# Last value group of the attention heads projected in two halves, other release points of output-weight units, three gather buffers

### What does this kernel compute?

```python
def recurrent(x):                                 # xn = layer norm of the input
    q, k, v = split(x @ w_qkv);  q, k = xpos(q), xpos(k)      # 16 heads of 128
    y = (q k^T * 128**-0.5 * decay_mask) v;  y = group_norm(y)
    return (silu(x @ w_g) * y) @ w_proj

def ffn(x):                                       # every token goes one of three ways
    d = argmax(x @ w_router.T)
    out0 = x + simple_bias
    out1 = x + x @ w_down.T @ w_up.T
    # transformer layer: keys and values from all tokens, causal, 16 heads of 128
    n = layer_norm(x);  q, k, v = n @ wq.T, n @ wk.T, n @ wv.T
    z = x + softmax(mask(q k^T / sqrt(128))) v @ wo.T
    out2 = z + gelu(layer_norm(z) @ w_ff1.T) @ w_ff2.T
    return where(d == 0, out0, where(d == 1, out1, out2))

out = x + recurrent(xn) * silu(ffn(xn))           # x: 4 x 2048 x 2048
```

### What does the change do?

- The last value group (heads 12 to 15) is split: group 3 is now columns 0 to 255 (heads 12, 13), projected beside heads 8 to 11 over all key tiles; a new group 4, columns 256 to 511 (heads 14, 15), is projected beside heads 12 and 13, half of the key tiles each. Both use the same weight units and the same buffer `vg[1]`. The units' slots, and what is guarded by the end of the projection, now wait for group 4. On even cores group 4 uses only PSUM banks 0 and 1.
- The output-weight units `PJ` (from the third quarter on) and the first `FQ` units are let go at other points of the projection: unit q of a quarter after about q/8 of the row tiles of the quarter before, instead of about q/4, rounded up.
- The odd cores get a third gather buffer `xg2`; gathers and transposes rotate over three, and each gather's place in GpSimd's order follows.

```diff
--- before.py
+++ after.py
@@ -51,6 +51,7 @@
     return [(o, min(w, total - o)) for o in range(0, total, w)]
 
 QN = 6
+XG = ["xg0", "xg1", "yo1", "yo2"]
 
 
 class Role:
@@ -70,6 +71,7 @@
         self.range_of = [r for r, (t, n, _, _) in enumerate(self.ranges) for _ in range(n)]
         self.NCH = own // 2
         self.by_range = 12 if left else 8
+        self.rows = 3 if left else 2
         self.plan()
 
     def plan(self):
@@ -162,6 +164,10 @@
                 a, m = h * NCH + cc, (h + 1) * NP + cc
                 self.at_sc[m], self.at_av[m + 1], self.at_e2[m + 2] = a, a, a
 
+    def values(self, g):
+
+        return (g, 0, 512) if g < 3 else (3, (g - 3) * 256, 256)
+
     def plan_ffn(self):
         nk = len(self.all_ch)
         split = [0, 3, 6, 8, 10] if self.L == 0 else [0, 5, 10, 14, 16]
@@ -190,7 +196,8 @@
         ph = [prep(0, [("FV", 0, t) for t in range(self.TT)])]
         for h in range(H):
             g = h // 4 + 1
-            fv = [("FV", g, t) for t in range(split[h % 4], split[h % 4 + 1])] if g < 4 else []
+            at = split if g < 4 else [0, self.TT // 2, self.TT, self.TT, self.TT]
+            fv = [("FV", g, t) for t in range(at[h % 4], at[h % 4 + 1])]
             ph.append(prep(h + 1, fv) if h + 1 < H else [])
         self.fpieces = [x for p in ph for x in p]
         self.fidx = {x: m for m, x in enumerate(self.fpieces)}
@@ -200,7 +207,8 @@
         self.pbank, self.pprev, last = [], [], {}
         ended, held = [0, 1, 6], set(self.inside.values())
         for m, x in enumerate(self.fpieces):
-            banks = (0, 1) if x[0] != "FV" and x[1] > self.late else (0, 1, 6)
+            last_heads = x[1] > self.late if x[0] != "FV" else x[1] == 4 and self.late < H
+            banks = (0, 1) if last_heads else (0, 1, 6)
             bank = next(k for k in ended if k in banks)
             self.pbank.append(bank)
             self.pprev.append(last.get(bank))
@@ -228,7 +236,8 @@
         self.loose = []
         for h in range(H):
             big = [x for x in ph[h + 1] if x[0] in ("FK", "FV")]
-            wide = [self.all_ch[x[2]][1] if x[0] == "FK" else 512 for x in big for _ in range(4)]
+            wide = [self.all_ch[x[2]][1] if x[0] == "FK" else self.values(x[1])[2]
+                    for x in big for _ in range(4)]
             T = sum(wide)
             late = 3 if big and big[-1][0] == "FK" else 0
             for i in range(self.TL):
@@ -388,7 +397,7 @@
                 if g % 2:
                     self.guard[len(un)] = ("early", 9 + q)
                 add(("FV", g, q), U_FV + g * 4 + q, 9 + q if g % 2 else vs[q],
-                    ("fp", self.fidx[("FV", g, TT - 1)]))
+                    ("fp", self.fidx[("FV", g if g < 3 else 4, TT - 1)]))
 
         def fk(h):
             add(("FK", h), U_FK + h, kk[h % 4], ("fp", self.fidx[("FK", h, len(self.all_ch) - 1)]))
@@ -465,8 +474,8 @@
         ex.setdefault(after(self.pidx[("R1",)]), []).append(("wup",))
         for st in range(self.OT):
             m = self.pidx[("R2", self.range_of[st])]
-            if st >= 2:
-                m = max(m, self.pidx[("TS", st - 2, 1)])
+            if st >= self.rows:
+                m = max(m, self.pidx[("TS", st - self.rows, 1)])
             ex.setdefault(after(m), []).append(("slot", st))
         self.extra = ex
 
@@ -668,6 +677,7 @@
         self.mw = [m.new(f"mw{i}", [P, P], BF16) for i in range(4)]
         self.m1 = m.new("m1", [P, P], BF16)
         self.xg = [m.new(f"xg{i}", [P, C], BF16) for i in range(2)]
+        self.xg += [m.new(f"xg{i}", [P, C], BF16) for i in range(2, r.rows)]
         m.top = z1
         self.stg = m.new("stg", [P, C], F32)
         m.top = z1
@@ -1276,10 +1286,11 @@
                                   start=(ct == 0), stop=(ct == CT - 1))
             else:
                 st, hf = x[1], x[2]
-                pe.wait_ge(s["xg%d" % (st % 2)], c.at("xg%d" % (st % 2), st))
+                xg = XG[st % r.rows]
+                pe.wait_ge(s[xg], c.at(xg, ("g", st)))
                 for k in range(8):
                     i = pe.transpose(self.bf(m % 3)[:, k * P:(k + 1) * P],
-                                     b.xg[st % 2][:, (hf * 8 + k) * P:(hf * 8 + k + 1) * P], eye)
+                                     b.xg[st % r.rows][:, (hf * 8 + k) * P:(hf * 8 + k + 1) * P], eye)
             i.then_inc(s["pc"], c.up("pc", m))
             if m in r.at_sc:
                 self.pe_scores(pe, r.at_sc[m], eye)
@@ -1930,8 +1941,9 @@
                     pe.wait_ge(s[self.wsem(w)], c.at(self.wsem(w), w))
                     c0, cw = r.all_ch[x[2]]
                 else:
+                    vg, v0, vw = r.values(x[1])
                     for q in range(4):
-                        w = ("FV", x[1], q)
+                        w = ("FV", vg, q)
                         pe.wait_ge(s[self.wsem(w)], c.at(self.wsem(w), w))
                 for ct in range(CT):
                     if kind == "FK":
@@ -1939,9 +1951,9 @@
                         i = pe.matmul(ps[:, 0:cw], wt[:, ct * P:(ct + 1) * P], b.xn[:, ct, c0:c0 + cw],
                                       start=(ct == 0), stop=(ct == CT - 1))
                     else:
-                        wt = b.ring[self.slot(("FV", x[1], ct // 4))]
-                        i = pe.matmul(ps[:], b.xn[:, ct, x[2] * P:(x[2] + 1) * P],
-                                      wt[:, (ct % 4) * 512:(ct % 4) * 512 + 512],
+                        wt = b.ring[self.slot(("FV", vg, ct // 4))]
+                        i = pe.matmul(ps[:, 0:vw], b.xn[:, ct, x[2] * P:(x[2] + 1) * P],
+                                      wt[:, (ct % 4) * 512 + v0:(ct % 4) * 512 + v0 + vw],
                                       start=(ct == 0), stop=(ct == CT - 1))
                     if ct == CT - 1:
                         i.then_inc(s["fp"], c.up("fp", m))
@@ -2051,8 +2063,8 @@
         if j == 0:
             if g >= 2:
                 pe.wait_ge(s["cx"], c.at("cx", g - 2))
-            if k == 0 and h % 4 == 0:
-                pe.wait_ge(s["fve"], c.at("fve", r.fidx[("FV", h // 4, r.TT - 1)]))
+            if k == 0 and h in (0, 4, 8, 12, 14):
+                pe.wait_ge(s["fve"], c.at("fve", r.fidx[("FV", h // 4 + (h == 14), r.TT - 1)]))
         p = self.width(b.pb[ti % r.npb][:, 0:cw], k)
         i = pe.matmul(self.width(b.ps[4 + g % 2][:, 0:cw], k),
                       b.vg[(h // 4) % 2][:, j, (h % 4) * P:(h % 4 + 1) * P], p,
@@ -2236,9 +2248,11 @@
                                       ).then_inc(s["q2"], c.up("q2", ("k", m)))
             elif x[0] == "FV":
                 g, t = x[1], x[2]
-                if g >= 2 and t == 0:
+                if g in (2, 3) and t == 0:
                     dve.wait_ge(s["fa"], c.at("fa", 4 * (g - 1) * r.TL - 1))
-                dve.tensor_copy(b.vg[g % 2][:, t, :], ps[:]).then_inc(s["fve"], c.up("fve", m))
+                vg, v0, vw = r.values(g)
+                dve.tensor_copy(b.vg[vg % 2][:, t, v0:v0 + vw], ps[:, 0:vw]
+                                ).then_inc(s["fve"], c.up("fve", m))
             elif x[0] == "KN":
                 h, ch = x[1], x[2]
                 cw = r.all_ch[ch][1]
@@ -2593,7 +2607,7 @@
             if key[0] == "PJ" and key[1] >= 2 or key[0] == "FQ" and key[1] < 4:
                 p, q = key[1:] if key[0] == "PJ" else (4, key[1])
                 if q:
-                    n = (p - 1) * r.OT + (q * r.OT + 3) // 4 - 1
+                    n = (p - 1) * r.OT + q * r.OT // 8 - 1
                     pool.wait_ge(s["pj"], c.at("pj", n))
             for j in r.halve.get(key, []):
                 x = r.halved[j]
@@ -2637,7 +2651,7 @@
                 pool.wait_ge(s["fq"], c.at("fq", H * r.NR - 1))
         elif kind == "fp":
             pool.wait_ge(s["fp"], c.at("fp", r.fidx[("FK", H - 1, len(r.all_ch) - 1)]))
-            pool.wait_ge(s["fp"], c.at("fp", r.fidx[("FV", 3, r.TT - 1)]))
+            pool.wait_ge(s["fp"], c.at("fp", r.fidx[("FV", 4, r.TT - 1)]))
         else:
             pool.wait_ge(s["cx"], c.at("cx", H * r.NR - 1))
 
@@ -2650,18 +2664,18 @@
             pool.dma_start(out=b.wup[0:32, :], in_=d["wupT"]).then_inc(s["wup"], c.up("wup", 0, 16))
             return
         st = x[1]
-        g = "xg%d" % (st % 2)
+        g = XG[st % r.rows]
         pool.wait_ge(s["dve"], c.at("dve", ("ix", r.range_of[st])))
         if st == 0:
             for q in range(4):
                 row = "row%d" % ((r.TT - 1 - q) % 4)
                 pool.wait_ge(s[row], c.at(row, r.TT - 1 - q))
-        if st >= 2:
-            pool.wait_ge(s["pc"], c.at("pc", r.pidx[("TS", st - 2, 1)]))
+        if st >= r.rows:
+            pool.wait_ge(s["pc"], c.at("pc", r.pidx[("TS", st - r.rows, 1)]))
         pool.indirect_dma_start(
-            out=b.xg[st % 2][:], out_offset=None, in_=d["xn_rows"][0:r.OWN, :],
+            out=b.xg[st % r.rows][:], out_offset=None, in_=d["xn_rows"][0:r.OWN, :],
```

(2 more changed lines are left out.)

### What did one profiled run look like?

How to read it: one execution, slowest core, us unless ns; L and a number is a source line. 1 busy time by engine, 2 the same in 40 slices (tenths; PEclk the granted TensorE clock), 3 DMA queues, 4 the chain that set the end, 5 groups by cost and what they waited for, 6 DMA issues and landing times.

```text
span 1820.7 us, 33556 instructions; the slowest of 8 cores (1784.6 to 1820.7 us)
## 1 busy us (share of the span) xinstructions
PE 1674.7 (92%) x13133; PEld 1031.5 (57%) x13135; DVE 1094.0 (60%) x2082; ACT 737.8 (41%) x1373; POOL 250.7 (14%) x447
## 2 busy tenths in 40 slices
PE   3789999999999999898999999999998777999994
PEld 1444444444656666543844555555554356999994
DVE  4858644344878865298633667667677779313324
ACT  3530000000323352288612566566567778232151
POOL 0000011011111112100200011011101001322224
PEclk9999999999999999998999999999999979999997
DMA  8996849589999975868763789999867156899954
GB/s 212 305 267 163 172 66 186 76 137 161 177 184 231 231 150 87 231 193 219 231 107 72 99 111 157 116 113 154 129 109 160 21 134 186 243 301 293 255 140 77
DMA packets 74007, 302.94 MB, mean 166 GB/s; under 512 B 11530, under 2 KB 14602, under 8 KB 68594
## 3 DMA queue, kind: packets, MB, share of 16 engines
q0 software_dynamic: 49216, 225.38, 65.6%
q1 hardware_dynamic: 24052, 74.48, 13.2%
q10 hardware_dynamic: 576, 0.86, 0.2%
HBM read 436.30 MB, written 89.13 MB: 289 GB/s over the span
## 4 chain that ended last, share of the span: by engine, by line
PE 47%; DVE 4%; ACT 4%; DMA 3%; issue 2%; POOL 0%; ACTq 0%; DVEq 0%; POOLq 0%
PE ps L2474 13%; PE ps L1943 12%; PE ps L1939 10%; PE ps L1661 3%; PE ps L1235 2%; ACT b_pb L2167 2%; DVE b_dsum L2292 2%; PE ps L2030 1%; PE ps L1845 1%; PE ps L2057 1%; DMA b_xg<-xn_rows,b_gx 1%; PE ps L2309 1%; DMA b_ring<-wb 1%; DMA out_own<-b_y,b_oi 1%; ACT b_xn L1783 1%
## 5 line engine op out<-in xcount | busy, mean ns | idle before, releaser
L866 PE MATMUL ps<-b_ring,b_xn 128*128 128x512 bf16 x1664 | 375.4, 384 | 7.1 <-DMA b_ring<-wu 6.6
L2167 ACT ACTIVATE b_pb<-ps,b_bz 128x384 bf16<-128x384 f32 x464 | 258.2, 578 | 187.2 <-PE ps L2030 143.4
L1235 PE MATMUL ps<-b_xn,b_ring 128*128 128x256 bf16 (+1 forms) x1536 | 271.5, 328 | 5.4 <-DMA b_ring<-wu 3.9
L866 PEld LDWEIGHTS ps<-b_ring,b_xn 128*128 128x128 bf16 x1664 | 162.0, 99 | 196.2 <-issue 10.0
L1939 PE MATMUL ps<-b_xn,b_ring 128*128 128x512 bf16 x1024 | 256.0, 382 | 0.7 <-DMA b_ring<-wu 0.7
L2292 DVE TENSOR_TENSOR b_dsum<-b_dsum,b_pb 128x384 f32<-128x384 f32 x368 | 204.4, 555 | 82.5 <-ACT b_pb L2167 71.5
L1943 PE MATMUL ps<-b_ring,b_xn 128*128 128x512 bf16 x1024 | 246.2, 379 | 0.0
L1235 PEld LDWEIGHTS ps<-b_xn,b_ring 128*128 128x128 bf16 x1536 | 148.2, 98 | 94.9 <-issue 8.2
L2539 DVE TENSOR_TENSOR b_x<-ps,b_x 128x384 f32<-128x384 f32 x128 | 71.3, 557 | 165.7 <-PE ps L2474 165.7
L2612 POOL DMA_DIRECT2D b_ring<-wu x161 | 86.6, 548 | 544.7 <-PE ps L1235 138.1
L1943 PEld LDWEIGHTS ps<-b_ring,b_xn 128*128 128x128 bf16 x1024 | 95.4, 98 | 85.4 <-issue 0.2
(11 more groups left out here) (212 smaller groups left out, 2164.0 us busy)
## 6 DMA issues: line engine op xcount, KB each, us to landing
b_ring<-wu POOLq DMA_DIRECT2D x161, 512.0 KB, 14.3
wb<-wu POOLq DMA_DIRECT2D x128, 512.0 KB, 11.8
b_ring<-wb POOLq DMA_DIRECT2D x128, 512.0 KB, 8.4
b_xb<-x_all SPq DMA_DIRECT2D x20, 1024.0 KB, 17.0
b_tab<-tabf SPq DMA_DIRECT2D x16, 768.0 KB, 13.0
b_tk<-tabk SPq DMA_DIRECT2D x40, 256.0 KB, 15.5
b_xp<-x_cols SPq DMA_DIRECT2D x24, 256.0 KB, 4.9
out_own<-b_xp SPq DMA_DIRECT2D x24, 256.0 KB, 6.1
```

Source lines behind the costliest of these rows:

```text
L866: i = pe.matmul(b.ps[n % 4][:], b.xn[:, ct, t * P:(t + 1) * P], w[:, (ct % 4) * 512:(ct % 4) * 512 + 512], start=(ct == 0), stop=(ct == CT ...
L1235: i = pe.matmul(ps[:, 0:cw], wt[:, ct * P:(ct + 1) * P], b.xn[:, ct, r.L * P + c0:r.L * P + c0 + cw], start=(ct == 0), stop=(ct == CT - 1))
L2167: act.activation(b.pb[ti % r.npb][:, 0:cw], b.ps[2 + ti % 2][:, 0:cw], AF.Exp, bias=b.bz[:, h % 2, k:k + 1]).then_inc(s["ex"], c.up("ex", ti))
```

### How long did it take before?

| | us |
|---|---|
| median of 3 runs (lowest to highest) | 2021.02 (1822.21 to 2062.13) |
| the profiled execution: its own time | 1822.58 |
| its span, slowest core (7) | 1820.7 |
| spans, cores 0 to 7 | 1818.9, 1809.9, 1789.2, 1814.4, 1786.0, 1784.6, 1797.0, 1820.7 |
| TensorE busy, core 7 | 1674.7 (92%) |
| VectorE, ScalarE, GpSimd busy, core 7 | 1094.0, 737.8, 250.7 |
| gathers and their transposes (line 1281), core 7 | 694.7 to 755 |
| output projection (line 1661), core 7 / core 0 | 777.4 to 878 / 699.8 to 856 |
| FV matmuls (line 1943), core 7 / core 0 | 927.2 to 1377 / 919.2 to 1220 |
| FK matmuls (line 1939), core 7 / core 0 | 912.5 to 1454 / 910.0 to 1271 |
| 16 matmuls 512 wide / 256 wide in the chain (line 1235) | 3.45 / 1.75 |

### What happened to the run time?

Run time went up by 0.84%.

The changed kernel is slower, by under 1%: it takes 1.0084 of the time before, with a 95% interval of 1.0043 to 1.0124. Its median over five executions is 1838.95 us, against 1829.5 us of the kernel before on the same occasions. The mean is 1838.5 us for the changed kernel (four executions) and 1823.3 us for the kernel before (three). In the profiled execution core 0 ends last, at 1836.7 us.

A forecast was written before the change was run, and what follows sets the result against it. TensorE, with gaps, was taken to bound both kinds of core. Core 7: 1821 - 7 - 7 - 5 = 1802; core 0: 1819 - 4 - 6 + 0 = 1809, setting the end; 1809 us predicted, 1793 to 1821 in 8 of 10 cases.

The forecast's parts named there:

- the size of the delayed loads: Loads for the stage after the heads: value weights held until head 13 delay them, 8 us at most.
- the other side: Slower case: delayed loads and slowed row transfers, 8 us each at most, hidden work worth nothing; end at 1832 us.
- heads of the even cores: Heads on core 0: matmuls moved into heads 12 and 13 hide about a third in TensorE's gaps; 4 us less.
- The odd cores: Core 7: 7 us less in heads, 7 by gathers, 5 by output units, from 1821 to 1802 us.
- The gathers: Gathered rows before the output projection: a third buffer sends a gather earlier; 7 us less on odd cores, nothing on even.
- the other spacing: Output projection: a weight unit sent after two tiles of six instead of five; 5 us less on core 7, 6 on core 0.

### Why was the prediction wrong?

The prediction was 1809 us, 1793 to 1821, a little faster. Measured were 1838.95 us and a ratio of 1.0084 (1.0043 to 1.0124): slower.

**Main cause.** On the even cores the second half of the last value group holds four ring slots until head 13 is over. GpSimd sends all weight units in one fixed order, and seven units whose slots are free or come free early stand behind those four. So it waits 49.0 us, the DMA engines lie idle (busy share 0.01 from 1225 to 1255 us), and then eleven units of 512 KB go out at once. The residual rows that VectorE adds in the next stage are sent by SyncE 15 us later, share the engines with this burst, and take up to 41.8 us instead of 16.7. VectorE waits 21.9 us for them, TensorE 22.3 us for VectorE, and the stage grows from 71.0 to 93.2 us. With only the order of the loads changed, so that the seven units go ahead, the stage took 73.2 us and core 0 ended 23.6 us earlier (1813.1 us; 19.8 us earlier in the means). With the release 15 us sooner and the order as it was, the wait fell to 12.9 us. In the means over several executions core 0 lost 25.9 us, 19.8 of them by this; the rest is longer heads.

The Trainium skill, "DMA: Bandwidth & Descriptors", section "Issuing engines are not separate DMA queues", says that transfers started by SyncE, ScalarE and GpSimd run on the same 16 DMA engines and interleave. The trace agrees: from 1270 to 1310 us 1.09 MB of SyncE's rows and 4.76 MB of GpSimd's units moved side by side.

**The step that failed first: the size of the delayed loads.** The prediction named this very danger (value weights held until head 13 delay the loads of the next stage) and priced it at 8 us at most, from no row, and left it out of its sum. It measured 22.2 us of stage on core 0, 21.0 to 26.1 on the even cores. The prediction mentions neither the order in which GpSimd must send the loads nor the other transfers of that stage. So even the time given for the other side, 1832 us, was below what came.

**The step that failed second: heads of the even cores.** Forecast were 4 us less on core 0; the heads grew from 381.7 to 389.8 us, and with the even cores unsplit they took 381.7 again. The prediction supposed that the matmuls taken out beside heads 8 to 11 shorten them in full, but for 1 us on the odd cores where the heads come closer to ScalarE's pace, and asked only how much heads 12 and 13 could hide. That 1 us is the term that was too small. Heads are measured here from the writing of one head's bias to the next one's. On core 0, with 17.5 us of matmuls moved, intervals 8 to 11 became 1.2 us shorter and intervals 12 to 14 9.1 us longer. With half its filling gone, TensorE waits 8.7 us for exponentials in intervals 8 to 11, where it did not wait for any before; a granted clock of 0.93 in one of them cost 1.5 us more, and some 5 us are not accounted for by waits. The idle time that was to be filled at one end was opened at the other. On core 7, with 28 us moved, intervals 8 to 11 became 18.7 us shorter and intervals 12 to 14 8.4 us longer.

The second half may use only two PSUM banks on even cores. In intervals 12 to 14 TensorE waits 1.2 us in all for VectorE, which empties the banks, and 3.1 us before, so the trace shows no price of this; no run tried three banks there.

**A premise that did not hold.** The prediction took it that cores 7 and 0 end within 2 us of each other, so that only what helps both counts. That was so in the one profiled execution (1820.7 and 1818.9 us). In the mean of 15 executions core 7 ends at 1824.3 us and core 0 at 1810.4, so up to 14 us gained on core 7 count without any gain on core 0. The sum also adds up spans; the device time is 2 us above the last core's span (1838.95 beside 1836.7), so the sum gives 1811 us.

**What was right, and what was luck.** The odd cores: core 7 was forecast at 1802 us and ended at 1803.7 in the profiled execution. In four executions it ended at 1803.7 to 1813.7, 1809.2 in the mean, 15 us below the kernel before; 19 were forecast. Its heads gave 10.0 us (8 forecast less 1 given back), but with other terms than those of the forecast: heads 8 to 11 gave less than supposed and the later heads hid more, about 70% of the moved work instead of a third. That the sum came out near is luck. The gathers: core 7's output projection starts 9.0 us earlier (7 forecast), with the wait for gathered rows down from 6.8 to 1.8. That start varies: over the four odd cores in four profiled executions, of kernels whose odd cores all run the changed code, it lies 6.2 us earlier in the mean. The projection itself, by the other spacing, is 6.2 us shorter (5 forecast), but the queries after it are 6.9 longer, with 5.1 us of waiting for ScalarE's queries, so this term gave nothing; the feed-forward layer took 2.0 more. On the even cores the projection became shorter by 10.0, 5.5, 0.2 and 6.1 us (cores 0, 2, 4, 6; 6 forecast), yet with the even cores unsplit and the spacing kept core 0 ended only 1.5 us earlier than before in the means.

**The sum.** Between the two profiled executions core 0 gained 9.4 us up to the heads, lost 8.1 in them and 22.2 in the output-matrix stage, and gained 2.6 in the feed-forward layer: 18 us later, 1818.9 to 1836.7. In the means it is 26 us later, and the runs divide it: 1810.4 before, 1808.9 with the spacing alone, 1816.5 with the split too but the loads in the other order (7.6 us, the heads), 1836.3 as changed (19.8 us, the order of the loads). Without the split on the even cores the kernel takes 0.9935 of the time before (0.991 to 0.9959), median 1814.24 us, which is near the forecast; core 7 sets this time.

### What carries over to other kernels?

When a buffer is held longer, look at the queue that refills it: with loads sent in one fixed order, what counts is what stands behind the held slot, and whether the burst after the wait meets transfers of other queues (here eleven units at once, and rows that took 41.8 us instead of 16.7). Work moved from a full stage to one with gaps is worth what the first stage gives back less what the second grows by, and each has to be read for every kind of core (18.7 less 8.4 us on core 7, 1.2 less 9.1 on core 0). One profiled execution can mislead on which core is last and by how much: compare the cores over several. Follow a wait one engine further than the line that names it: here "VectorE" was a transfer.

### What did the runs show of the hardware?

Rows and units did not share the DMA engines evenly. Core 0, 1270 to 1310 us, by DMA queue (packets, MB, share of 16 engines; q1 has the rows of SyncE, q0 the units of GpSimd), kernel before and then changed:

```profile
q1 hardware_dynamic: 4610, 3.96, 44.9%
q0 software_dynamic: 664, 2.41, 40.1%
```

```profile
q0 software_dynamic: 1308, 4.76, 84.3%
q1 hardware_dynamic: 1104, 1.09, 16.1%
```

The rows moved 1.09 MB in 40 us instead of 3.96. The counts of packets of the two queues are close in the changed kernel (1104 and 1308), but a packet of rows carries 0.99 KB (1.09 MB over 1104) and one of units 3.6 KB (4.76 MB over 1308). Whether the size of its packets is what gives a queue the smaller share of bytes stays open, as no run changed it.
